# A third buffer, another order of scatters, values and transposes, and the experts' normalising on VectorE

**Profile.** How to read it: one execution, slowest core, us unless ns; L and a number is a source line. 1 busy time by engine, 2 the same in 40 slices (tenths; PEclk the granted TensorE clock), 3 DMA queues, 4 the chain that set the end, 5 groups by cost and what they waited for, 6 DMA issues and landing times. The chain is left out here.

```text
span 685.3 us, 17032 instructions
## 1 busy us (share of the span) xinstructions
PE 528.3 (77%) x6014; PEld 458.9 (67%) x6014; DVE 442.7 (65%) x1494; ACT 285.6 (42%) x658; POOL 271.7 (40%) x320
## 2 busy tenths in 40 slices
PE   0888989999898697988968888661079999999930
PEld 0777778787677575866857666551079998989820
DVE  2368768877886845778758297654137877777730
ACT  2444335434525434335444252120036766666640
POOL 2123221212113534112363210375304777777773
PEclk9999999999999989999999899855569999999985
DMA  4210001010100101000111000011642222221100
GB/s 132 103 32 18 25 9 33 27 32 9 33 25 25 40 25 48 25 9 25 48 42 32 10 17 17 18 43 40 143 94 65 72 74 80 65 76 51 32 18 0
DMA packets 36801, 29.29 MB, mean 43 GB/s; under 512 B 5948, under 2 KB 34119, under 8 KB 36464
## 3 DMA queue, kind: packets, MB, share of 16 engines
q1 hardware_dynamic: 29616, 18.73, 9.7%
q0 software_dynamic: 4992, 8.54, 3.9%
q10 hardware_dynamic: 2112, 0.95, 0.7%
HBM read 17.70 MB, written 12.31 MB: 44 GB/s over the span
## 5 line engine op out<-in xcount | busy, mean ns | idle before, releaser
L807 POOL TENSOR_TENSOR qk_tok<-rot_a,rot_b 128x512 f32<-128x512 f32 x32 | 40.5, 1267 | 191.8 <-PE ps_vg L556 139.3
L1196 POOL DMA_INDIRECT out_y<-yo,hx x92 | 90.7, 986 | 33.1 <-issue 32.8
L926 DVE TENSOR_TENSOR s<-ps_s,consts 128x512 f32<-128x512 f32 x128 | 83.2, 682 | 0.7 <-PE ps_s L567 0.7
L723 ACT ACTIVATE q_par<-ps_qk,consts 128x256 f32<-128x256 f32 x64 | 26.8, 471 | 133.5 <-PE ps_qk L575 133.5
L292 POOL DMA_INDIRECT scratch<-h,row x64 | 62.9, 983 | 30.6 <-issue 18.3
L1242 DVE SCALAR_TENSOR_TENSOR a_sb<-g_sb,hx,ps_gu 128x128 f32<-128x128 f32 x184 | 55.3, 342 | 29.9 <-ACT g_sb L1167 29.9
L1091 PE MATMUL ps_gu<-wide_hi,hT_hi 128*128 x184 | 60.6, 329 | 1.6 <-DVE hT_lo L1232 1.6
L1112 PE MATMUL ps_y<-down,aT 128*128 x368 | 50.4, 280 | 10.8 <-ACT aT L1172 10.3
L819 POOL TENSOR_TENSOR ln_r<-ln_v,minus_half 128x4 f32<-128x4 f32 x16 | 16.5, 1033 | 102.8 <-DVE ln_v L173 102.8
L575 PE MATMUL ps_qk<-consts,qk_tok 128*128 128x128 f32 x128 | 23.9, 315 | 42.5 <-POOL qk_tok L807 42.5
L943 DVE TENSOR_TENSOR gated<-og,ps_t 128x512 f32<-128x512 f32 x30 | 20.6, 688 | 55.1 <-PE ps_t L621 55.1
(11 more groups left out here) (166 smaller groups left out, 1486.3 us busy)
## 6 DMA issues: line engine op xcount, KB each, us to landing
hx<-scratch SPq DMA_DIRECT2D x92, 66.0 KB, 1.9
xT<-in_xT SPq DMA_DIRECT2D x32, 128.0 KB, 2.7
x_tok<-in_x SPq DMA_DIRECT2D x16, 256.0 KB, 2.8
out_y<-yo,hx POOLq DMA_INDIRECT x92, 2.3
wide<-in_gu SPq DMA_DIRECT2D x1, 1024.0 KB, 5.0
down<-in_dp SPq DMA_DIRECT2D x1, 1024.0 KB, 7.0
scratch<-h,row POOLq DMA_INDIRECT x64, 2.3
scratch<-pad SPq DMA_DIRECT2D x15, 66.0 KB
```

The source lines that it names most:

```text
L807: pool.tensor_tensor(qk_tok[n % 2][:].rearrange("p c d -> p (c d)"), rot_a[:], rot_b[:], ALU.add).then_inc(qktok_done, 1)
L926: dve.tensor_tensor(s32[(n + 1) % 2][g][:].rearrange("p (r i) -> p r i", i=P), ps_s[g][:].rearrange("p (r i) -> p r i", i=P), causal_mask, ...
L1196: pool.indirect_dma_start(args["out"], bass.IndirectOffsetOnAxis(ap=hx[q % HX][:, c, D + 2:D + 3].bitcast(I32), axis=0), yo[q % YO][:, c, ...
```

**Timings so far.**

- time, median of 3 runs: 687.19 us (686.94 to 687.22)
- the profiled execution's own time: 687.09 us
- its span: 685.3 us
- TensorE, VectorE, ScalarE, GpSimd busy in the span: 528.3, 442.7, 285.6, 271.7 us
- attention, 17 to 440 us: TensorE, VectorE, ScalarE, GpSimd busy: 363.84, 297.44, 170.34, 118.57 us
- between the stages, 440 to 500 us: the same: 16.39, 24.27, 6.49, 29.84 us
- experts, 500 to 660 us: the same: 146.46, 115.25, 100.97, 106.61 us
- squares of the values, read of the projected values (ScalarE, each): 0.60 us
- one indirect store or scatter on GpSimd: 0.97 us and a gap of 0.30 us

**Computes.**

```python
q, k, v, g = x @ wq, x @ wk * KEY_DIM ** (-0.5), x @ wv, x @ wg
qr = q * cos + rotate_every_two(q) * sin
kr = k * cos + rotate_every_two(k) * sin
qk = einsum('bhik,bhjk->bhij', qr, kr) * mask          # decay mask, causal
qk = qk / clip(abs(qk.sum(-1)), 1.0)
out = einsum('bhij,bhjd->bihd', qk, v)
out = out * rsqrt(mean(out * out, -1) + EPS)
x = layernorm(x + (silu(g) * out) @ wo)
probs = softmax(x @ router_weight.T)                   # the two largest, rescaled to sum 1
for each expert: acc += w * ((silu(gate) * up) @ down.T)   # gate, up = split(x @ gate_up.T)
x = layernorm(x + acc)
```

**Patch.** It has four parts. qk_tok gets a third buffer, and GpSimd's addition waits for the update of the pair before instead of the same pair's. The first two batches scatter two chunks per step over eight steps instead of four over four. TensorE runs the values of pair n ahead of the transposes of pair n + 2, and ScalarE's squares stand ahead of its copies of q and k. In the experts' stage VectorE normalises by (z - mean) * r instead of ScalarE's z * r + shift, one step earlier in the order, and GpSimd forms no shift.

```diff
-    qk_tok = [sb(f"qk_tok{i}", [P, 2, 2 * D], F32) for i in range(2)]
+    qk_tok = [sb(f"qk_tok{i}", [P, 2, 2 * D], F32) for i in range(3)]
...
                     scores(n + 1)
                 if main and odd:
                     transpose_h1(n)
-                if ahead:
-                    transpose_qk(n + 2)
                 if main:
                     values(n)
                 if ahead:
+                    transpose_qk(n + 2)
                     project_v(n + 2)
...
                 if odd:
                     spread(n, 1)
+                if main:
+                    square(n)
                 if ahead:
                     upper_qk(n + 2)
-                if main:
-                    square(n)
                 if ahead:
                     read_v(n + 2)
...
                     pool.wait_ge(rope_done, 2 * (n + 3))
-                    wait(pool, kv_done, n + 1)
-                    pool.tensor_tensor(qk_tok[n % 2][:].rearrange("p c d -> p (c d)"), rot_a[:], rot_b[:], ALU.add
+                    wait(pool, kv_done, n)
+                    pool.tensor_tensor(qk_tok[(n + 2) % 3][:].rearrange("p c d -> p (c d)"), rot_a[:], rot_b[:], ALU.add
                                        ).then_inc(qktok_done, 1)
...
-                for lag in range(3, 7):
+                for lag in range(3, 11):
                     batch = batch_at(n, lag)
-                    if batch and 4 * (lag - 3) < batch.n:
-                        batch.scatter(pool, 4 * (lag - 3), 4 * (lag - 2))
+                    if batch:
+                        each = 2 if batch.last <= NCH // 2 else 4
+                        if each * (lag - 3) < batch.n:
+                            batch.scatter(pool, each * (lag - 3), each * (lag - 2))
...
-            def normalise(q):
-                act.wait_ge(ln_r_done, 2 * (q + 1))
...
-                for c in range(4):
-                    act.activation(yo[q % YO][:, c, :], z[q % 2][:, c, :], ACT.Identity, scale=ln_r[q % 2][:, c:c + 1],
-                                   bias=ln_shift[q % 2][:, c:c + 1]).then_inc(y_done, 1)
...
-                if s % 4 == 2 and 0 <= (s - 10) // 4 < QUADS:
-                    normalise((s - 10) // 4)
...
-                pool.wait_ge(ln_r_done, 2 * q + 1)
-                pool.tensor_tensor(ln_shift[i][:], ln_mv[i][:, :, 0], ln_r[i][:], ALU.mult).then_inc(ln_r_done, 1)
...
+            def normalise(q):
+                dve.wait_ge(ln_r_done, q + 1)
...
+                for c in range(4):
+                    dve.tensor_scalar(yo[q % YO][:, c, :], z[q % 2][:, c, :], ln_mv[q % 2][:, c, 0:1],
+                                      ln_r[q % 2][:, c:c + 1], ALU.subtract, ALU.mult).then_inc(y_done, 1)
...
+                if s % 4 == 1 and 0 <= (s - 9) // 4 < QUADS:
+                    normalise((s - 9) // 4)
```

More of the change, by code:

```diff
@@ L536, in update @@
                 if within(n, NPAIR):
-                    k = qk_tok[n % 2]
+                    k = qk_tok[n % 3]
                     for c in range(2):
@@ L575, in transpose_qk @@
                     mm = pe.transpose(ps_qk[:, k * P:(k + 1) * P],
-                                      qk_tok[n % 2][:, k % 2, (k // 2) * D:(k // 2 + 1) * D], ident)
+                                      qk_tok[n % 3][:, k % 2, (k // 2) * D:(k // 2 + 1) * D], ident)
                 mm.then_inc(qkT_done, 1)
@@ L1030, in experts @@
     ln_mv = [sb(f"ln2_mv{i}", [P, 4, 2], F32) for i in range(2)]
-    ln_v, ln_t, ln_r, ln_shift = ([sb(f"ln2_{c}{i}", [P, 4], F32) for i in range(2)] for c in "vtrs")
+    ln_v, ln_t, ln_r = ([sb(f"ln2_{c}{i}", [P, 4], F32) for i in range(2)] for c in "vtr")
     ps_hT = ps("ps_hT", [P, GT])
@@ L1152, in upper_h @@
                 act.activation(hT_hi[q % 2][:], ps_hT[:], ACT.Copy).then_inc(hThi_done, 1)
-            def normalise(q):
-                act.wait_ge(ln_r_done, 2 * (q + 1))
-                if q >= YO:
-                    act.wait_ge(stored[(q - YO) % HX], 64 * ((q - YO) // HX + 1))
-                for c in range(4):
-                    act.activation(yo[q % YO][:, c, :], z[q % 2][:, c, :], ACT.Identity, scale=ln_r[q % 2][:, c:c + 1],
-                                   bias=ln_shift[q % 2][:, c:c + 1]).then_inc(y_done, 1)
             upper_h(0)
-            for s in range(TILES + 11):
+            for s in range(TILES + 2):
                 if s < TILES:
@@ L1233, in lower_h @@
                                   ).then_inc(hTlo_done, 1)
+            def normalise(q):
+                dve.wait_ge(ln_r_done, q + 1)
+                if q >= YO:
+                    dve.wait_ge(stored[(q - YO) % HX], 64 * ((q - YO) // HX + 1))
+                for c in range(4):
+                    dve.tensor_scalar(yo[q % YO][:, c, :], z[q % 2][:, c, :], ln_mv[q % 2][:, c, 0:1],
+                                      ln_r[q % 2][:, c:c + 1], ALU.subtract, ALU.mult).then_inc(y_done, 1)
             lower_h(0)
-            for s in range(TILES + 8):
+            for s in range(TILES + 11):
                 if s < TILES:
@@ L1258, in _ @@
                     i = q % 2
-                    wait(dve, ln_r_done, 2 * (q - 1))
+                    wait(dve, ln_r_done, q - 1)
                     layernorm_combine(dve, Chain(dve, ln_chain, LN_LINKS * q + LN_STATS), ln_st[i], ln_mv[i],
-                                      ln_v[i], ln_t[i], sign=-1.0)
+                                      ln_v[i], ln_t[i])
+                if s % 4 == 1 and 0 <= (s - 9) // 4 < QUADS:
+                    normalise((s - 9) // 4)
 def build(nc, args):
```

**Forecast.** The prediction took TensorE to set the pace in attention and GpSimd in the experts' stage. Attention -38 + 24 = -14 and some 2 more, experts -6 + 1: 687.2 - 16 - 5 = 666; it predicted 667 us, between 653 and 681.

**After the run.** Faster: a run takes 8.2% less time than it did.

The changed kernel takes 630.96 us (median of 4 runs, 628.91 to 631.27) against 687.07 us before: ratio 0.918, 95% interval 0.916 to 0.921.

The account below looks back on a forecast made before the run.

Parts of the forecast that it names:

- The wait for rotated q and k goes, 38 us of 42.5, with the third buffer named first: Attention, TensorE: transposes wait 42.5 us for GpSimd's addition; with a third buffer about 38 us of that should go.
- Some 2 us more from half-clock stretches behind long waits: Attention: some 2 us more gain, beside the net -14, from half-clock stretches behind long waits.
- The later read of the values takes 24 us back: Attention: the gate projection starts later behind the values, 0.7 net to about 0.9 us a pair, 24 us over 32 pairs.
- The third buffer only frees the addition: Attention, GpSimd: with a third buffer the addition waits only for the update one pair earlier; part of the 38 us.
- Experts: 6 us from GpSimd's shorter round, 1 given back: Experts' stage: without ln_shift GpSimd's round falls from 6.74 to about 6.46 us, -6 over 22 rounds; VectorE's later products return 1.

**Why the prediction was wrong.**

The forecast was 667 us, between 653 and 681; the kernel took 631. The direction was right, and so were the two stages in which time was gained, but most of the sizes were too small, and the main one by far was that of TensorE's clock.

The main cause of the measured 56 us is in attention, where 49 of them lie: TensorE no longer stops for the rotated q and k, 42.5 us before and 3.4 after. That gave 24.6 us less idle time, as other waits grew, and 16.7 us of clock that the long waits had cost. With the new order of values, transposes and squares put alone into the kernel before, it took 659.8 us instead of 684.4. The other 9 us are GpSimd's shorter round in the experts' stage.

- **The wait for rotated q and k goes, 38 us of 42.5, with the third buffer named first.** The size was right, 42.5 fell to 3.4 us, but the third buffer was not needed for it. With two buffers again in the changed kernel these waits came to 4.4 us, and with the new order alone, two buffers and four scatters a pair, to 13.6.
- **"Some 2 us more from half-clock stretches behind long waits."** This is the step that failed, and it is the largest part of the missing time, about 15 of 36 us. Before the change TensorE's granted clock in attention was 0.96 on average, after it 1.00; cut by pairs the low clock had cost 16.7 us, 14.1 of it in seven pairs behind waits of 1.5 to 4.4 us. With seven of these waits filled with needless matmuls, which took none of them away, the kernel was 9 us faster (675.1 against 684.4 us) and each filled pair went to 12.2 us, from 13.7 to 15.0. The clock's average was in the profile before; 4% of the 421 us of attention, 17 us, should have been priced as they stood. By the Trainium skill, page "TensorE: Matmul & The Clock Gate", section "HAM oscillation — how this bites in real kernels", a wait between bursts of matmuls can put the clock back, so that the next burst starts at the low rate; the trace agrees, with 0.80 and 0.88 behind waits of 4.4 us.
- **The later read of the values takes 24 us back.** Too much, by 9 us: TensorE's wait for it rose from 7.7 to 22.4 us, by 14.7. In 28 of 30 pairs the gate starts 2.55 us behind the values, where 2.8 was forecast, and before it was 1.9 on average and not the 1.6 of the one pair that was read; in about half the pairs the logits or the batch's sums fill part of the gap.
- **The third buffer only frees the addition.** A term was missing. Taken out of the changed kernel, it costs 7 us (637.9 us), while the waits for q and k stay gone. With two buffers the addition ran beside one decay of the state on VectorE in nearly every pair, and that decay took 1.0 to 1.2 us (two of them 1.8) instead of 0.25, 28 of the 56 decays; with three buffers that happens 12 times. By the timelines that delayed the residual and the normalised rows for which TensorE waits; no run lengthens or shortens the decay alone. By the Trainium skill, page "SBUF — State Buffer", section "Who interferes with whom", VectorE and GpSimd share a pair of ports which the one that comes first keeps for its whole instruction, and a tensor_scalar can be of the kind that needs it; the trace agrees: in the kernel before all 26 decays of over 1 us began behind the start of an addition and ended with it, within 0.1 us.
- **Experts: 6 us from GpSimd's shorter round, 1 given back.** The mechanism was right and the size too small: 9 to 10 us. The round lost 0.20 us of shift, but also its wait and 0.34 us of the gap ahead of the first store, 0.6 us in all, so that TensorE's own 6.3 us a quad set the pace instead of 6.74. With the shift alone put back into the changed kernel, read by nobody, the mean round was 6.77 us and the stage lost 10.8 us. VectorE's normalising gave nothing back that can be seen; its four instructions take 1.1 to 1.3 us a quad, not 0.9.

By the two traces the forecast missed some 15 us of clock, 9 us of the later read, 4 us in the experts' stage, 1 us of the waits for q and k and 8 us of TensorE's busy time that it had not named. The sum is 37 us, and the execution in the trace after was 2 us faster than the median.

Of attention's 49 us the parts are, by the ends of attention and within some 3 us: alone, the new order brings 28 and the spread scatters 19 (25 and 16 against a trace of the same attention code from the same chip); together, with two buffers, they bring 39 (not the sum of 47, as both shorten the same long waits: each alone won back some 10 us of the clock, both together 15); the third buffer adds 10, some 2 of it a dip of the clock in the run without it. The ledger of the trace is 24.6 us less idle time and 24.5 us less busy time. Of the latter 16.7 are the clock. The other 7.8 come with the new order: without the clock's share TensorE is busy 347 us before and 348 with the spread scatters alone, but 340 with the new order alone, 340 in the changed kernel with two buffers and 339 with three. Why the new order makes it less is not shown; the matmuls' ends are modelled, and a burst that is broken less often may show fewer such ends.

**What to carry to other kernels.**

When an engine that is almost always busy waits some microseconds now and then, price the wait twice: its own length, and the pair behind it at the granted clock that the page shows. A cheap test is to fill the wait with useless matmuls; if the time falls, the clock was on the path. Where several changes aim at one wait, run each alone: here the buffer that was thought to remove it did something else. Price a removed instruction by the start-to-start time of what stands around it, and look what runs beside it on the engine next door: here an addition that only moved in time shortened another engine's work.

**What the runs showed of the hardware that was not expected.**

- 182 extra matmuls in TensorE's idle time made the kernel 1.5% faster.
- A wait of 2.2 us is not always punished: behind the same wait of pair 15 the clock was 1.00 in the kernel before and 0.88 in the one with filled waits.
- A tensor_scalar of 128x66 on VectorE took 0.25 us alone and 1.0 to 1.2 us behind the start of a GpSimd tensor_tensor of 128x512. In the changed kernel two took 1.84 us: each began 0.5 us into a scatter on GpSimd, which ended as the addition began, and ended 0.1 us behind the addition.
- An indirect store on GpSimd starts 0.54 us behind the small shift, but 0.20 us behind the root itself, which takes five times as long.
